# Operand rows through DRAM in three attentions, and one region per expert in three expert stages

## What was changed

In the attentions `select` and its evictions are gone. SyncE stores the three parts of queries and keys to a DRAM buffer `operand_rows`, six rows for each of the 128 features, with three DMAs for each of the two, and loads them back with two DMAs for each half of the partitions, 512 bytes to a row. This is 1.57 MB out and as much back for each batch entry. The stores are issued at units 7 and 8, the loads at 9 and 10. In the third of these attentions the same queue also carries the numerators and the relative keys.

In the expert stages each expert has a region of 32 blocks in `dispatched` and `answers`, in which its rows follow one another over all parts; blocks that are full are worked off as they fill, the begun ones at the end. The stages have 71, 107 and 71 blocks. The parts have 8, 8 and 16 tiles, and 9, 16, 46 blocks for 8 experts or 13, 24, 70 for 12. Row loads and stores now go to an address read from a tile of block numbers. Gathers come in lists up to tiles 16, 24, 28 and 32. The buffers that are cleared have 454 blocks of 64 KB each, where they had 132.

```diff
-Q_PARTS, K_PARTS = (0, 0, 1, 1, 0, 2), (0, 1, 0, 1, 2, 0)
+Q_PARTS, K_PARTS = (0, 0, 0, 1, 1, 2), (0, 1, 2, 0, 1, 0)
+RUNS = (((0, 3, 0, True), (3, 2, 1, True), (5, 1, 2, True)), ((0, 3, 0, False), (3, 2, 0, False), (5, 1, 0, False)))
...
+            for loaded in self.rows_loaded:
+                pe.wait_ge(loaded, 2 * 16 * (b + 1))
...
+    def store_rows(self, sp, b, which, first):
+
+        sp.wait_ge(self.qk_split, b + 1)
...
+        for row, count, part, same in RUNS[which]:
+            frm = self.parts[:, part:part + (1 if same else count), which, :]
+            sp.dma_start(self.m.operand_rows[which, :, row:row + count, :],
+                         frm.broadcast_to([P, count, SEQ]) if same else frm).then_inc(self.rows_stored[which], 16)
+
+    def load_rows(self, sp, b, j, half, scored):
+
+        for which in range(2):
+            sp.wait_ge(self.rows_stored[which], 16 * len(RUNS[which]) * (b + 1))
+            sp.sem_inc(self.sync_fence, 1)
...
+        for which in range(2):
+            frm = self.m.operand_rows[which, :, :, :].rearrange("(g s d) n k -> s (d n) g k", s=2, d=HD)[half]
+            sp.dma_start(self.qk[HALF * half:HALF * half + DEPTH, which, j, :, :], frm).then_inc(self.rows_loaded[half], 16)
...
-SPANS = (8, 16, 8)
+SPANS = (8, 8, 16)
...
+REGION = TOKENS // P
+REGION_LOG2 = 5
+GATHERED = (16, 24, 28, 32)
...
+GATHER_LAG, GATHER_PACE = 4, 0.6
...
+def full_blocks(tiles, experts, top):
+
+    return tiles * top - (experts - 1)
...
+def begun_blocks(tiles, experts, top):
+
+    return tiles * top + experts - 1
...
+def rows_of(experts, top):
+
+    return (REGION * experts + parts_of(experts, top)[-1]) * P
...
+            def rows_at(buffer, n):
+                h = part_of(n)
+                b = n - first_block[h]
+                at = sp.value_load(slot_i[b:b + 1, h:h + 1], min_val=0, max_val=REGION * E + NBs[-1] - 1)
+                return by_block(buffer)[ds(at, 1)].rearrange("n p d -> (n p) d")
...
-                sp.dma_start(xb[:, n % XB_RING, :], xd[n * P:(n + 1) * P, :]).then_inc(xb_full[n % XB_RING], 16)
+                sp.dma_start(xb[:, n % XB_RING, :], rows_at(xd, n)).then_inc(xb_full[n % XB_RING], 16)
...
-        xd, yd = (nc.dram_tensor(n, [sum(blocks_of(L2_EXPERTS, 3)) * P, D], F32).ap() for n in ("dispatched", "answers"))
+        xd, yd = (nc.dram_tensor(n, [rows_of(L2_EXPERTS, 3), D], F32).ap() for n in ("dispatched", "answers"))
...
+        dispatch_parts = [buffer[a:min(a + at_once, rows_)].rearrange("(p r) d -> p (r d)", p=P) for buffer in (xd, yd)
+                          for a in range(0, rows_, at_once)]
```

More of the change, by code:

```diff
@@ L251, in __init__ @@
         self.raw, self.v_taken = raw, v_taken
-        self.proj_steps = raw + self.SELECTS
+        self.proj_steps = raw
         m.fresh()
@@ L257, in __init__ @@
         self.fv = m.carve(QT * D)
-        self.parts = [half(2 * SEQ) for _ in range(PARTS)]
+        self.parts = half(PARTS * 2 * SEQ).rearrange("p (n w k) -> p n w k", n=PARTS, w=2)
         self.left_over = m.carve(2 * SEQ)
@@ L280, in __init__ @@
         self.qk_split, self.v_split = sem("qk_split"), sem("v_split")
+        self.sync_fence = sem("sync_fence")
+        self.rows_stored = [sem(f"rows_stored{w}") for w in range(2)]
+        self.rows_loaded = [sem(f"rows_loaded{s}") for s in range(2)]
         self.fence, self.pool_fence = sem("fence"), sem("pool_fence")
@@ L356, in wait_qk @@
                 pool.wait_ge(self.proj_free, self.taken(b, self.v_taken - 1))
+                if not first:
+                    for stored in self.rows_stored:
+                        pool.wait_ge(stored, 16 * len(RUNS[0]) * b)
             def wait_v():
@@ L365, in splits @@
             v = [self.v[:, j, :, :, n, 0:HD].rearrange("p k h d -> p (k h) d") for n in range(PARTS)]
-            qk = split(b, self.parts, self.f, self.left_over, self.qk_chain, self.qk_split)
+            parts = [self.parts[:, n, :, :].rearrange("p w k -> p (w k)") for n in range(PARTS)]
+            qk = split(b, parts, self.f, self.left_over, self.qk_chain, self.qk_split)
             v = split(b, v, by_head(self.fv), by_head(self.left_over_v), self.v_chain, self.v_split)
@@ L454, in project_output @@
             pe.matmul(out, self.oT[:, qt, :], wo, start=(bias is None), stop=True).then_inc(self.out_full, 1)
[L456 to L467, removed]
         def banks(b, j):
             bank = ProjectionBanks(self, pe, b, j, True)
-            return project(b, j, bank) + [lambda n=n: select(b, bank, n) for n in range(self.SELECTS)]
+            return project(b, j, bank)
         def one(b, j, first, last):
             next_banks = [] if last else banks(b + 1, 1 - j)
-            pe.wait_ge(self.proj_free, self.taken(b, self.proj_steps))
+            for loaded in self.rows_loaded:
+                pe.wait_ge(loaded, 2 * 16 * (b + 1))
             for step in self.steps(last):
@@ L494, in tensor, with sync, one @@
         self.sequences(pe, one)
+    def store_rows(self, sp, b, which, first):
+        sp.wait_ge(self.qk_split, b + 1)
+        sp.sem_inc(self.sync_fence, 1)
+        if not first:
+            for loaded in self.rows_loaded:
+                sp.wait_ge(loaded, 2 * 16 * b)
+                sp.sem_inc(self.sync_fence, 1)
+        for row, count, part, same in RUNS[which]:
[5 more added lines that the diff above has]
+            sp.wait_ge(self.rows_stored[which], 16 * len(RUNS[which]) * (b + 1))
+            sp.sem_inc(self.sync_fence, 1)
+        if scored is not None:
+            sp.wait_ge(self.sc_full, scored)
+            sp.sem_inc(self.sync_fence, 1)
+        for which in range(2):
+            frm = self.m.operand_rows[which, :, :, :].rearrange("(g s d) n k -> s (d n) g k", s=2, d=HD)[half]
+            sp.dma_start(self.qk[HALF * half:HALF * half + DEPTH, which, j, :, :], frm).then_inc(self.rows_loaded[half], 16)
+    def sync(self, sp, each_unit=None):
+        def one(b, j, first, last):
+            for step in range(UNITS):
+                if each_unit is not None:
+                    each_unit(b, step, last)
+                if last:
+                    continue
+                for n in range(2):
+                    if step == self.ROWS_AT + n:
+                        self.store_rows(sp, b + 1, n, False)
+                    if step == self.LOAD_AT + n:
+                        self.load_rows(sp, b + 1, 1 - j, n, None if first else UNITS * b)
+        for n in range(2):
+            self.store_rows(sp, 0, n, True)
+        for n in range(2):
+            self.load_rows(sp, 0, 0, n, None)
+        self.sequences(sp, one)
     def scalar(self, act, take_projections, sign, before=None, slot_free=None, takes_turned=True, more_work=None):
@@ L522, in take_output @@
             act.activation(self.oT[:, qt, :], self.b_out[:, 0:P], ACT.Copy).then_inc(self.oT_ready, 1)
[L524 to L527, removed]
         def banks(b, j):
             bank = ProjectionBanks(self, act, b, j, False)
-            return take_projections(b, j, bank) + [lambda n=n: take_selected(b, j, bank, n) for n in range(self.SELECTS)]
+            return take_projections(b, j, bank)
         def one(b, j, first, last):
@@ L701, in _ @@
             A.gpsimd(pool, each_unit=negate_top)
+        @block.sync
+        def _(sp):
+            A.sync(sp)
         @block.tensor
@@ L1089, in store, with each_unit @@
                     .then_inc(p_stored[u % P_RING], 16)
[L1091 to L1097, removed]
+            def each_unit(b, u, last):
+                store(b, u)
+                if u == 5:
+                    band(b, 1)
+                if u == PAIRS + 5 and not last:
+                    band(b + 1, 0)
             band(0, 0)
-            A.sequences(sp, one)
+            A.sync(sp, each_unit)
             for s in range(P_RING):
@@ L1684, in _, with parts_of @@
                         combine(c, ex - 1)
-SPANS = (8, 16, 8)
+SPANS = (8, 8, 16)
 FIRST_TILE = [sum(SPANS[:h]) for h in range(len(SPANS))]
 WIDEST = max(SPANS)
-PADS = 8
+REGION = TOKENS // P
+REGION_LOG2 = 5
+GATHERED = (16, 24, 28, 32)
 W_RING, XB_RING, Y_RING, G_RING = 8, 8, 4, 8
 AHEAD = 3
-def blocks_of(experts, top):
-    return [tiles * top + experts for tiles in SPANS]
+GATHER_LAG, GATHER_PACE = 4, 0.6
[3 more added lines that the diff above has]
+    return tiles * top + experts - 1
+def parts_of(experts, top):
+    ends = [full_blocks(FIRST_TILE[h] + SPANS[h], experts, top) for h in range(len(SPANS) - 1)]
+    ends.append(begun_blocks(TILES, experts, top))
+    return [end - start for start, end in zip([0] + ends, ends)]
+def rows_of(experts, top):
+    return (REGION * experts + parts_of(experts, top)[-1]) * P
 def sparse_experts(nc, m, name, keep, w, wr, experts, top, package, resident, xd, yd, area, weights_ready, cleared, func, gated=False,
@@ L1706, in sparse_experts @@
     E, K, HT = experts, top, WIDEST
-    NBs = blocks_of(experts, top)
-    NB, blocks = max(NBs), sum(NBs)
```

(112 more changed lines are left out.)

66 lines of the change are left out of this document (33 added, 33 removed).

## The program it belongs to

```python
# attentions 0, 2 and 3, each with its own terms added to or weighing the scores
scores = jnp.einsum('bhqd,bhkd->bhqk', q, k)          # heads of HD = 8
out = jnp.einsum('bhqk,bhkd->bhqd', softmax(scores), v) @ Wo
...
# experts: layer 1 (8 experts, best 2), layer 2 (12, best 3), layer 3 (8, best 2)
vals, idx = jax.lax.top_k(x @ Wr, TOP_K)
comb = (jax.nn.one_hot(idx, N_EXPERTS) * jax.nn.softmax(vals)[..., None]).sum(axis=1)
gate = jax.nn.silu(jnp.einsum('td,edh->eth', x, Wg)); up = jnp.einsum('td,edh->eth', x, Wu)
out = jnp.einsum('etd,te->td', jnp.einsum('eth,ehd->etd', gate * up, Wd), comb)
```

## The kernel as it stood

| | us |
|---|---|
| median of 3 runs (range) | 3765.89 (3760.68 to 3768.39) |
| profiled execution (span) | 3765.45 (3763.7) |
| attention 0, about 50 to 690 | PE 88% busy, DVE 82%; DVE waited 81.5 us for scores from 100 to 660 |
| expert stage 1, blocks from about 1100 to 1312 | PE 151.1 busy |
| attention 2, about 1370 to 2040 | PE 90%, DVE 82%, ACT 86% |
| expert stage 2, blocks from about 2092 to 2455 | below |
| attention 3, about 2650 to 3345 | PE 84%, DVE 82%; DMA a third busy |
| expert stage 3, blocks from about 3490 to 3715 | below |
| the selection products, whole kernel | PE 378.5, 2304 matmuls; their evictions ACT 224.6, 384 |
| queue q1, whole kernel | 264.85 MB, 24.6% of 16 engines' span |

### One profiled run, no edit

How to read it: one execution, slowest core, us unless ns; L and a number is a source line. 1 busy time by engine, 2 the same in 40 slices (tenths; PEclk the granted TensorE clock), 3 DMA queues, 4 the chain that set the end, 5 groups by cost and what they waited for, 6 DMA issues and landing times. The chain is left out here.

```text
span 3763.7 us, 77407 instructions
## 1 busy us (share of the span) xinstructions
PE 2870.1 (76%) x20969; PEld 2101.9 (56%) x20969; DVE 2418.0 (64%) x8183; ACT 2045.7 (54%) x4794; POOL 1098.7 (29%) x1397
## 2 busy tenths in 40 slices
PE   5888888554757658888897588829788888887784
PEld 3555555332446536666665478725555555566684
DVE  5888888846364448888878522243588788788422
ACT  4666666402411148888886244413688787753121
POOL 2222222002044321111110550341544454510614
PEclk8667767555869958778775699969687777768897
DMA  6000000000037500000000487716333333354564
GB/s 247 1 0 0 0 0 0 1 0 1 0 98 201 163 27 2 1 1 0 0 1 1 147 227 200 212 35 281 94 88 89 95 89 90 94 102 87 172 181 130
DMA packets 368862, 297.01 MB, mean 79 GB/s; under 512 B 163046, under 2 KB 314956, under 8 KB 367588
## 3 DMA queue, kind: packets, MB, share of 16 engines
q1 hardware_dynamic: 354276, 264.85, 24.6%
q0 software_dynamic: 14336, 29.39, 2.6%
HBM read 168.55 MB, written 125.57 MB: 78 GB/s over the span
## 5 line engine op out<-in xcount | busy, mean ns | idle before, releaser
L509 ACT ACTIVATE scratch<-scratch 128x256 f32<-128x256 f32 x1536 | 696.0, 502 | 346.3 <-POOL scratch L698 165.0
L417 PE MATMUL bank<-ident,scratch 128*128 128x128 f32 x3072 | 668.5, 356 | 99.1 <-DVE scratch L582 78.8
L417 PEld LDWEIGHTS bank<-ident,scratch 128*128 128x128 f32 x3072 | 431.9, 177 | 336.3 <-issue 195.4
L582 DVE SCALAR_TENSOR_TENSOR scratch<-bank,scratch 128x512 f16<-128x512 f32 x768 | 524.4, 683 | 58.2 <-ACT scratch L517 36.1
L406 PE MATMUL bank<-keep 48*128 48x256 bf16 x1536 | 370.7, 332 | 24.0 <-DVE scratch L1175 10.7
L464 PE MATMUL bank<-scratch,select 128*128 128x256 bf16 x2304 | 378.5, 311 | 7.1 <-POOL scratch L349 7.1
L436 PEld LDWEIGHTS bank<-scratch 128*128 128x128 f16 x6144 | 297.7, 105 | 116.7 <-DVE scratch L588 77.7
L436 PE MATMUL bank<-scratch 128*128 128x27 bf16 (+1 forms) x6144 | 290.8, 180 | 67.3 <-DVE scratch L588 64.1
L2011 POOL DMA_INDIRECT scratch<-answers,scratch x224 | 212.1, 947 | 419.1 <-DMA answers<-scratch 257.0
L1806 PE MATMUL bank<-scratch,arena 128*128 128x128 f32 x2464 | 333.6, 279 | 0.0
L517 ACT ACTIVATE scratch<-bank 128x512 f16<-128x512 f32 x512 | 300.7, 587 | 58.5 <-PE bank L417 57.2
(11 more groups left out here) (249 smaller groups left out, 4714.3 us busy)
## 6 DMA issues: line engine op xcount, KB each, us to landing
arena<-in_experts SPq DMA_DIRECT2D x176, 256.0 KB
numerators<-scratch SPq DMA_DIRECT2D x256, 168.0 KB
arena<-in_experts SPq DMA_DIRECT2D x132, 322.0 KB
relative_keys<-scratch SPq DMA_DIRECT2D x32, 832.0 KB, 3.5
scratch<-dispatched SPq DMA_DIRECT2D x308, 64.0 KB
answers<-scratch SPq DMA_DIRECT2D x308, 64.0 KB
arena<-relative_keys SPq DMA_DIRECT2D x128, 144.0 KB
scratch<-numerators SPq DMA_DIRECT2D x32, 312.0 KB, 3.6
```

What stands on the lines that cost most here:

```text
L417: ins = pe.transpose(self.b_tr[u % 2][:, (e * QT + kt) * P:(e * QT + kt + 1) * P], self.p[:, u % P_RING, e, self.pad + kt * P:self.pad + ( ...
L509: ins = act.activation(self.p[:, u % P_RING, e, self.numbers], self.s[:, u % S_RING, e, :], ACT.Exp, bias=self.ext[:, u % S_RING, e:e + 1] ...
L582: dve.scalar_tensor_tensor(self.pT[:, slot, 1, :], self.b_tr[u % 2][:, :], NUMERATOR_SCALE, self.pT[:, slot, 0, :], ALU.mult, ALU.subtract ...
```

## A guess before measuring

TensorE was taken to bound the expert stages block by block, TensorE and VectorE the attentions. Expert stages -170, selection products -155, row copies +25 and clearing +115 gave -185 us, hence 3,580 us, range 3,490 to 3,690.

## On the chip

The kernel now needs 3.5% more time.

The kernel became slower: 3894.76 us (median of 4 runs, 3887.4 to 3905.55) against 3764.36 us for the kernel before, measured beside it (4 runs, 3760.68 to 3768.39), a ratio of 1.0348 with a 95% interval of 1.0321 to 1.0376. The span of the profiled execution is 3903.8 us, 140.1 us more than before.

A forecast was written before the change was run, and what follows sets the result against it.

The forecast's parts named there:

- the blocks saved: Expert stages: 17, 25 and 17 fewer blocks at 2.4 to 2.5 us each without stalls, about 145 us saved.
- The scatters of the shorter first parts: Expert stages: shorter first parts may catch the scatters unfinished, +30 us.
- The clearing ahead of the first attention: Start: cleared buffers grow from 17 to 59.5 MB ahead of the first rows; first attention near 170 instead of 55, +115 us.
- The selection products: Attentions: their removal returns VectorE's waits for TensorE, 60 to 70 us in each of the first two, 25 in the third, -155 us.
- The row copies through DRAM: Attentions: 3.1 MB a batch, some 11 us, hidden behind nine units except in each first batch, +25 us.
- The tails: Ends of the expert stages: only four tiles left to gather, about 20 us off each tail.
- The slower side: Row copies late in every batch, 48 times by 8 us, and expert parts stalling for scatters: about 3,850 us; chance of slower 0.07.

## Looking back

### Why the prediction was wrong, point by point

The forecast was 3,580 us (3,490 to 3,690) and faster; measured were 3,894.8 us, a ratio of 1.0348 (1.0321 to 1.0376) to 3,764.4 us.

**The main cause: SyncE's issue of the row transfers in the expert stages.** It cost 227 us: that much the kernel lost against the same kernel with fixed addresses. An expert stage works block by block: SyncE loads the weights and 128 rows of a block, TensorE multiplies, SyncE stores the result. The forecast multiplied the blocks saved (59 of 308) by the 2.4 to 2.5 us a block that TensorE had needed, for -145 us, and took for granted that TensorE would go on setting the pace. The change also made the address of each row load and each store a number that SyncE reads from SBUF. With it the row load and the store start 1.12 us behind the issue ahead of them instead of 0.39 and 0.48 us; the weight load, whose address was read before the change too, stays at 1.1 to 1.2. That is 3.35 us a block on SyncE's queue, where 2.07 had been enough. In the second stage SyncE had waited 52 us for other engines and now waited 10: it set the pace.

The stretches of blocks took 821 us instead of 718, although they hold a fifth fewer blocks. With the addresses fixed, and all else as after the change, they took 589 us, and the kernel 3667.8 us, 227 us less than after the change and 2.6% less than before it. So the 59 blocks are worth the 129 us that separate 718 from 589, near the 145 forecast; the step that failed is the assumption that the pace per block would stay. With the addresses fixed the kernel lies inside the forecast range, 88 us above the 3,580.

The miss could have been seen in advance: in the trace of the kernel before, the first weight loads of the second expert stage, each with such a read and no wait between them, start 1.1 us apart (2100.69, 2101.81, 2102.92 us). Three of them are 3.3 to 3.4 us, and over the 246 intervals between blocks of the three stages that is 820 to 830 us; 821 were measured.

With the read kept and only its use dropped, in one run, the stretches took 736 us: 147 us for the reads, and 85 us that go by the queue to the address taken from a register (2.98 us a block on it there, 3.35 after the change). The store started 0.92 us behind the row load instead of 0.48, so a read adds about 0.44 us. The Trainium skill, DMA: Bandwidth & Descriptors, section Latency and other measured facts, gives a floor of about 600 ns for a `tensor_load`. No run here shows whether SyncE's read is one; what it adds to the spacing is smaller, and that decides for this kernel. Part of the read may lie in the issue, which is shorter beside it (0.32 instead of 0.43 us).

**The scatters of the shorter first parts: not borne out.** The forecast added 30 us for expert parts that would find their rows not yet scattered. SyncE waited 59.7 us for scatters before the change and 51.8 after it, each time ahead of the first block of a stage, and in none of the three stretches of blocks after the change. With the addresses fixed, at the faster pace, it waited 6.5 us in all for them inside the stretches.

**The clearing ahead of the first attention: right.** The forecast said that 59.5 MB instead of 17 would land in order of issue ahead of the first rows, and put the first attention off by 115 us. The first scores came 125.5 us later. With the same bytes cleared in pieces during that attention, the first scores came at 58.2 us, the attention took 620.6 us as before the move, and the kernel took 3772.2 us, 123 us less. So it was the place in the queue and not the volume. By the Trainium skill, DMA: Bandwidth & Descriptors, section Queues, rings and completion order, each DMA engine takes the descriptors of one ring in order; the trace agrees: of the row stores issued behind the clearing one landed 86.3 us after its issue, against 3.4 us at most where the clearing was spread. Their issue too was held, 84 us for six against 3.0.

**The selection products: right in direction, oversized.** The selection products were matmuls that arranged the rows of the next batch entry; the change sends these rows through DRAM instead. The forecast gave back most of what VectorE waited for TensorE, 155 us over three attentions (60 to 70, 60 to 70 and 25). They became shorter by 27, 17 and 20 us, 64 in all. The failed step was to lay those waits to the selection. In attention 0 before the change, a batch entry had VectorE waits of 1.69 and 0.95 us in the units that project the next queries and keys, and of 1.55 and 0.74 us where the selection began. The second pair went; the first stayed, 2.27 and 0.95 us in the kernel after. Over 16 batch entries that is 37 us less and 9 us more, which makes the 27. In the other units VectorE already went from one instruction to the next, a unit every 2.1 us: it is busy 536 us of attention 0 before and after. So of the 111 us that TensorE was busy with selection in attention 0 most had run beside a busy VectorE. Products put back, six idle ones in 10 to 13 of the sixteen units (959 to 1,247 more matmuls recorded in an attention), left the attentions at 621, 639 and 654 us, no longer than without; they raised the clock as well, so their own price is not told apart.

In attention 2 the wait for TensorE's transposes stayed as it was, 90 us before and 92 after; its 17 us came from small waits, that for ScalarE among them (5 us after the first scores before the change, at most 1 after it). In attention 3 VectorE waited 11 us for scores before the change and, apart from the wait for the first rows, 11 after it. What fell there was the wait for ScalarE, from 34 to 19 us, and small ones. So that its 20 us lie near the forecast 25 is in part luck: it fits the evictions that left ScalarE, which no run took apart.

**The lower clock after the change: no cause.** The granted clock fell from 0.71 to 0.76 in the attentions to 0.52 to 0.62, when the products had left TensorE, and its transposes went from 356 to 422 ns on average. With extra products on TensorE the clock stood at 0.84 to 0.89, and the kernel took 3893.2 us, as after the change. So the lower clock does not explain the slower kernel. In the units of attention 0 that project the next queries and keys the clock was low in this run too (0.50 from 304 to 312 us), so their part, in which a wait grew from 1.69 to 2.27 us with the change, stays open.

**The row copies through DRAM: right, oversized.** They hid behind the nine units in every batch entry but the first; TensorE waited for rows once in each attention, and nowhere else. These waits were 10 us in the second and 27 us in the third attention, but the way from the last gather to the first scores became only 2.2 and 9.3 us longer there. In the first, with the clearing out of the way, the scores came 2.6 us later than before the change. That is 14 us against the 25 forecast.

**The tails: right, a little oversized.** Fewer tiles to gather at the end gave 12, 22 and 12 us, 46 in all, against about 60 forecast.

**The slower side.** The sentence on it named rows that come late in every batch entry, 48 times by 8 us, and expert parts that stall for their scatters, and put the kernel at about 3,850 us. Its sum does not come out: 48 times 8 is 384 us, which on 3,580 gives 3,964. Neither of the two happened. The kernel did become slower, but by the issue of the expert rows, which was no part of it, so a chance of 0.07 for slower was too low: an engine whose only work is to issue had not been added up.

### What to carry to other kernels

Add up the queue of the issuing engine per block, as one adds up a compute engine, and by the distance from one start to the next: here three issues, one of them with its address read, took 2.07 us and fitted in 2.4; with all three addresses read they took 3.35 and did not. When a transfer stands at the head of a queue, ask what waits behind it; the same 59.5 MB cost 123 us ahead of the first rows and made the attention no longer behind them. Work taken from an engine is worth only the waits in those very units, to be read from the timeline of one period and not from the sum of a stage.

### What the runs showed of the hardware that was not expected

- Using a register as the address seems to cost as a second item beside reading it: the store started 0.48 us behind the row load with a fixed address, 0.92 us with a read that nobody uses (one run), 1.12 us when the read number was the address.
- The granted clock of a stretch can be misleading near the start. From 220 to 300 us of the kernel after it reads 1.00, and from 380 to 420 us 0.50, yet 64 transposes took the same 17.61 us of TensorE in 40 us in both:

```profile
260.00:300.00 40.00, 17.61 (x64) 11.44 (x64) 1.00 0.20 41
...
380.00:420.00 40.00, 17.61 (x64) 11.44 (x64) 0.50 0.19 39
```

  A set of four transposes took 1.11 us at 223 us, where the record reads 1.00, and 0.66 us with the extra products at 1621 us, where it reads 1.00 too. So the durations, not that reading, say which of the two levels (1.2 or 2.4 GHz) held: the lower one from 220 to 300 us.
- Behind bulk transfers the issuing engine itself is held up: six stores of rows took 84 us to issue behind 59.5 MB of clearing, and 3.0 us without it ahead of them; the last clearing pieces took 21 us for two.
